# Two layers of cond-attention: one epsilon, one negation and one power -1/2 for the statistics of two layer norms

## The edit

The statistics of input t+1 and of the attention result t-2 get one tile with two halves. ScalarE adjusts both with one pair of instructions over eight columns, in the place where it adjusted the y statistics; the adjustment at the end of its step goes. GpSimd raises both to the power -1/2 in one instruction over eight columns at the head of its step, then normalises x, then y. Steps with only one of the two due work on four columns. ScalarE's instructions gain waits on the norms that read the tile before.

```diff
-        x_stat = two("x_stat", [128, G, 2])
-        x_adj = two("x_adj", [128, 2, G])
-        x_rstd = two("x_rstd", [128, G])
+        stat = two("stat", [128, 2, G, 2])
+        adj = two("adj", [128, 2, 2 * G])
+        rstd = two("rstd", [128, 2 * G])
...
-        y_stat = two("y_stat", [128, G, 2])
-        y_adj = two("y_adj", [128, 2, G])
-        y_rstd = two("y_rstd", [128, G])
...
                                       head_of[l][:, :].unsqueeze(1).broadcast_to([128, G, h])
                                       ).then_inc(R[f"shapes{l}"], 1)
 
-            def rstd(name, adj, rstd_, s):
-
-                wait(pool, name + "adj", s + 1)
-                nc.gpsimd.tensor_tensor(rstd_[:, :], adj[:, 1, :], neg_half[:, :], ALU.pow).then_inc(
-                    S[name + "rstd"], 1)
-
-            def norm(name, src, adj, rstd_, dst, s, done, *free):
-
-                wait_apart(pool, (name + "rstd", s + 1), *free)
+            def both_rstd(t, p, x_due, y_due):
+
+                wait(pool, "nadj", t + 2)
+                first, end = (0 if x_due else G), (2 * G if y_due else G)
+                nc.gpsimd.tensor_tensor(rstd[p][:, first:end], adj[p][:, 1, first:end], neg_half[:, first:end],
+                                        ALU.pow).then_inc(S["nrstd"], 1)
+
+            def norm(part, src, p, dst, t, done, *free):
+
+                wait_apart(pool, ("nrstd", t + 2), *free)
                 for i in range(G):
-                    last = nc.gpsimd.tensor_scalar(dst[:, i, :], src[:, i, :], adj[:, 0, i:i + 1], rstd_[:, i:i + 1],
-                                                   ALU.add, ALU.mult)
+                    c = part * G + i
+                    last = nc.gpsimd.tensor_scalar(dst[:, i, :], src[:, i, :], adj[p][:, 0, c:c + 1],
+                                                   rstd[p][:, c:c + 1], ALU.add, ALU.mult)
                 last.then_inc(S[done], 1)
 
-            rstd("x", x_adj[0], x_rstd[0], 0)
-            norm("x", x_now[0], x_adj[0], x_rstd[0], xn[0], 0, "xnorm")
+            both_rstd(-1, 1, True, False)
+            norm(0, x_now[0], 1, xn[0], -1, "xnorm")
             shapes(0)
 
             def body(t, m, p, n, a, b, c, d, e, extra=lambda t, point: None):
                 q = 1 - p
+                if n is not None or c is not None:
+                    both_rstd(t, p, n is not None, c is not None)
                 if n is not None:
-                    rstd("x", x_adj[q], x_rstd[q], t + 1)
-
-                    norm("x", x_now[q], x_adj[q], x_rstd[q], xn[q], t + 1, "xnorm", ("xt", t))
+                    norm(0, x_now[q], p, xn[q], t, "xnorm", ("xt", t))
                 if c is not None:
-                    rstd("y", y_adj[p], y_rstd[p], t - 2)
-
-                    norm("y", by_seq(y_sb[p][:, :]), y_adj[p], y_rstd[p], yn[p], t - 2, "z", ("zt", t - 3))
+                    norm(1, by_seq(y_sb[p][:, :]), p, yn[p], t, "z", ("zt", t - 3))
                 if a is not None:
 
                     wait_apart(pool, ("krsum", t + 1), ("ekt", t - 1))
...
                 if i == G - 1:
                     last.then_inc(S[name + "sums"], 1)
 
-            def stats_of(name, sums, stat, s, *free):
+            def stats_of(name, sums, part, p, s, *free):
 
                 wait_apart(dve, (name + "sums", s + 1), *free)
                 for i in range(G):
-                    last = nc.vector.bn_aggr(stat[:, i, :], sums[:, i, :])
+                    last = nc.vector.bn_aggr(stat[p][:, part, i, :], sums[:, i, :])
                 last.then_inc(S[name + "stat"], 1)
 
             def vec(l, v):
...
 
                 dve.wait_ge(x_now_in[s], 16)
                 sums_of("x", lambda i: x_now[s][:, i, :], x_sums[s])
-                stats_of("x", x_sums[s], x_stat[s], s)
+                stats_of("x", x_sums[s], 0, 1 - s, s, ("nadj", s - 1))
 
             first_stats(0)
 
...
                     nc.vector.reciprocal(q_rsum[q][:, :, 0:hb], b_y[:, :, 128:128 + hb]).then_inc(S["qrsum"], 1)
                 if later:
 
-                    stats_of("x", x_sums[p], x_stat[p], t + 2, ("xadj", t + 1))
+                    stats_of("x", x_sums[p], 0, q, t + 2, ("nadj", t + 1))
                 extra(t, 1)
                 if b is not None:
                     wait(dve, "qrsum", t)
...
                     wait(dve, "ynorm", t)
                     sums_of("y", lambda i: y_sb[q][:, one(i)], y_sums[q])
 
-                    stats_of("y", y_sums[q], y_stat[q], t - 1, ("yadj", t - 2))
+                    stats_of("y", y_sums[q], 1, q, t - 1, ("nadj", t + 1))
                 if e is not None:
                     wait(dve, "out", t - 3)
                     if e == 0:
...
             act.dma_start(mask0_i[:, :], mask0).then_inc(mask_in, 16)
             act.dma_start(mask1_f[:, :], mask1.rearrange("b t one -> b (t one)")).then_inc(mask_in, 16)
 
-            def adjust(name, stat, adj, s):
-
-                wait(act, name + "stat", s + 1)
-                nc.scalar.activation(adj[:, 1, :], stat[:, :, 1], ACT.Copy, bias=EPS)
-                nc.scalar.activation(adj[:, 0, :], stat[:, :, 0], ACT.Copy, scale=-1.0).then_inc(S[name + "adj"], 1)
+            def adjust(t, p, x_due, y_due):
+
+                if x_due:
+                    wait(act, "xstat", t + 2)
+                if y_due:
+                    wait(act, "ystat", t - 1)
+                wait(act, "xnorm", t if x_due else NSTEP)
+                wait(act, "z", t - 3)
+                both = stat[p][:, :, :, :].rearrange("t k b v -> t (k b) v")
+                first, end = (0 if x_due else G), (2 * G if y_due else G)
+                nc.scalar.activation(adj[p][:, 1, first:end], both[:, first:end, 1], ACT.Copy, bias=EPS)
+                nc.scalar.activation(adj[p][:, 0, first:end], both[:, first:end, 0], ACT.Copy, scale=-1.0
+                                     ).then_inc(S["nadj"], 1)
 
             def high_parts(l):
                 act.wait_ge(RL["w_gain"][l], 1)
                 nc.scalar.copy(w_hi[:, l], w_gain[:, l]).then_inc(RL["w_hi"][l], 1)
 
             high_parts(0)
-            adjust("x", x_stat[0], x_adj[0], 0)
+            adjust(-1, 1, True, False)
 
             def extra_setup(t, point):
                 if (t, point) == (0, 0):
-                    adjust("x", x_stat[1], x_adj[1], 1)
+                    adjust(0, 0, True, False)
                     act.wait_ge(R["cond_half"], 1)
                     nc.scalar.activation(cond_tanh[:, :], cond_half[:, :], ACT.Tanh).then_inc(R["cond_tanh"], 1)
                 elif (t, point) == (0, 1):
...
                     wait(act, "y", t - 2)
                     nc.scalar.activation(eq_t[q][:, :], b_q[:, :], ACT.Exp, bias=bq_col[:, b:b + 1]
                                          ).then_inc(S["eq"], 1)
-                if c is not None:
-                    adjust("y", y_stat[p], y_adj[p], t - 2)
+                if (n is not None or c is not None) and not (isinstance(t, int) and t == 0):
+                    adjust(t, p, n is not None, c is not None)
                 if d is not None:
                     wait(act, "zt", t - 2)
                     for i in range(G):
...
                         last = nc.scalar.activation(v_sb[p][:, one(i)], b_v[:, one(i)],
                                                     ACT.Copy, scale=valid[:, bass.ds(t * G + i, 1)])
                     last.then_inc(S["vs"], 1)
-                if not isinstance(t, int) or t + 2 < NSTEP:
-                    adjust("x", x_stat[p], x_adj[p], t + 2)
                 if d is not None:
                     wait(act, "u", t - 2)
                     nc.scalar.activation(tanh_t[q][:, :], u_t[q][:, :], ACT.Tanh).then_inc(S["th"], 1)
```

More of the change, by code:

```diff
@@ L64, in cond_attention @@
         spread = [sb(f"spread{l}", [G * HEADS[l], 512], F16) for l in (0, 1)]
-        neg_half = sb("neg_half", [128, G])
+        neg_half = sb("neg_half", [128, 2 * G])
         w_raw = sb("w_raw", [128, 2, 4, 128])
@@ L154, in cond_attention @@
               for n in "w_gain w_hi w_lo shift bias_ps bq_ps bq biases".split()}
-        names = ("xsums xstat xadj xrstd xnorm xt xh xl qm qmax qmaxt qmaxT qc eq k kmax kexp krsum ekn ekt ek "
-                 "v vs kv at y qrsum ynorm ysums ystat yadj yrstd z zt u th h out res dout")
+        names = ("xsums xstat nadj nrstd xnorm xt xh xl qm qmax qmaxt qmaxT qc eq k kmax kexp krsum ekn ekt ek "
+                 "v vs kv at y qrsum ynorm ysums ystat z zt u th h out res dout")
         S = {n: sem("s_" + n) for n in names.split()}
```

## The program it belongs to

```python
xn = _layernorm(x, norm_scale, norm_bias)          # (x - mu) * rsqrt(var + 1e-5) * scale + bias
q = xn @ Wq + bq;  k = xn @ Wk + bk;  v = xn @ Wv + bv
k = jnp.where(mask, -jnp.inf, k);  v = jnp.where(mask, 0.0, v)
q = jax.nn.softmax(q, axis=-1)                     # over a head's channels
k = jax.nn.softmax(k, axis=2)                      # over the tokens
attn = jnp.einsum('bhse,bhsd->bhed', k, v)
y = jnp.einsum('bhtd,bhed->bhte', q, attn)
h = _layernorm(y, ...) * (1.0 + scale) + shift     # scale, shift from cond
h = jax.nn.silu(h) @ film_out_W + film_out_b
return x + h
```

## Baseline

| what | value |
|---|---|
| time, median of 3 runs | 173.98 us (173.92 to 182.76) |
| span of the profiled execution | 172.0 us |
| its own time | not recorded apart from the three runs |
| busy: PE, PEld, DVE, ACT, POOL | 155.6, 106.1, 128.5, 111.9, 118.1 us |
| share of the chain that ended last | PE 74%, POOL 11%, issue 5%, DVE 4%, ACT 2%, DMA 2% |
| PE busy in 60 to 80, 80 to 100, 100 to 120, 120 to 140 us | 20.00 of 20.00 us in each |
| POOL busy in the same stretches | 15.03, 15.88, 16.24, 15.07 us |

### Profiler output for the unedited kernel

The page is one execution under the profiler, slowest core; times in us unless marked ns, Lnnn a source line. Parts: engine busy times, 40 slices in busy tenths (PEclk is TensorE's granted clock), DMA queues, the critical chain, the costliest instruction groups (busy, mean ns, idle before and its releaser), DMA issues.

```text
span 172.0 us, 3958 instructions
## 1 busy us (share of the span) xinstructions
PE 155.6 (90%) x1105; PEld 106.1 (62%) x1105; DVE 128.5 (75%) x445; ACT 111.9 (65%) x405; POOL 118.1 (69%) x246
## 2 busy tenths in 40 slices
PE   0778999999899999999999999999999999985861
PEld 0043668647577777767676768585858585864650
DVE  1888379796899797979796969696969685848321
ACT  2115745567887777777777777787878777783510
POOL 3387968787698959696969696969696954555300
PEclk9999999999999999999999999999999999999555
DMA  4245403404026101010101010101020202020422
GB/s 143 68 143 168 124 8 118 124 2 121 5 60 186 61 4 61 0 61 0 63 0 65 0 61 6 63 0 63 4 61 0 61 6 61 0 61 4 122 61 61
DMA packets 14803, 9.79 MB, mean 57 GB/s; under 512 B 972, under 2 KB 13376, under 8 KB 14786
## 3 DMA queue, kind: packets, MB, share of 16 engines
q1 hardware_dynamic: 14660, 9.54, 17.5%
q10 hardware_dynamic: 126, 0.04, 0.1%
HBM read 5.32 MB, written 2.10 MB: 43 GB/s over the span
## 4 chain that ended last, share of the span: by engine, by line
PE 74%; POOL 11%; issue 5%; DVE 4%; ACT 2%; DMA 2%; POOLq 0%; SPq 0%; DVEq 0%; ACTq 0%
PE b_out L771 9%; PE b_y L752 8%; PE b_kv L729 7%; PE b_v L799 5%; PE b_k L781 4%; PE b_xt L715 4%; POOL yn L315 3%; PE b_q L790 3%; POOL ekn_t L337 3%; PE b_out L709 3%; PE b_k L736 3%; PE b_k L735 3%; PE b_v L763 2%; PE b_q L744 2%; PE b_v L709 2%
## 5 line engine op out<-in xcount | busy, mean ns | idle before, releaser
L337 POOL TENSOR_SCALAR ekn_t<-ek_t,k_rsum 128x128 f32<-128x128 f32 x64 | 23.3, 381 | 17.6 <-DVE k_rsum L517 14.1
L614 ACT ACTIVATE ek_t<-b_k,k_nmax 128x128 f32<-128x128 f32 x64 | 22.6, 366 | 17.0 <-DVE k_nmax L499 16.8
L315 POOL TENSOR_SCALAR yn<-y_sb,y_adj,y_rstd 128x128 f32<-128x128 f32 x64 | 28.6, 461 | 1.9 <-issue 0.7
L315 POOL TENSOR_SCALAR xn<-x_now,x_adj,x_rstd 128x128 f32<-128x128 f32 x64 | 27.6, 445 | 2.0 <-POOL x_rstd L308 0.3
L606 ACT ACTIVATE u_t<-b_v,film_b,film_a 128x128 f32<-128x128 f32 x64 | 23.9, 457 | 2.1 <-PE b_v L799 2.1
L308 POOL TENSOR_TENSOR x_rstd<-x_adj,neg_half 128x4 f32<-128x4 f32 x16 | 16.9, 1055 | 10.9 <-ACT x_adj L561 10.9
L627 ACT ACTIVATE v_sb<-b_v,valid 128x128 f32<-128x128 f32 x64 | 18.2, 368 | 8.8 <-PE b_v L765 8.8
L308 POOL TENSOR_TENSOR y_rstd<-y_adj,neg_half 128x4 f32<-128x4 f32 x16 | 16.1, 1008 | 8.5 <-ACT y_adj L561 8.5
L771 PE MATMUL b_out<-w_raw,h_t 128*128 128x128 f32 x128 | 20.4, 307 | 0.0
L771 PEld LDWEIGHTS b_out<-w_raw,h_t 128*128 128x128 f32 x128 | 17.1, 208 | 4.0 <-issue 4.0
L752 PE MATMUL b_y<-attn,eq_t 128*128 128x144 f32 (+1 forms) x128 | 18.8, 290 | 0.8 <-DVE attn L493 0.8
(11 more groups left out here) (131 smaller groups left out, 362.7 us busy)
## 6 DMA issues: line engine op xcount, KB each, us to landing
x_now<-in_x_dram SPq DMA_DIRECT2D x8, 256.0 KB, 2.9
xs<-in_x_dram SPq DMA_DIRECT2D x8, 256.0 KB, 3.5
x_now<-xs SPq DMA_DIRECT2D x8, 256.0 KB, 2.3
out_dram<-xs SPq DMA_DIRECT2D x8, 256.0 KB, 2.2
w_raw<-in_weights_dram SPq DMA_DIRECT2D x2, 256.0 KB, 3.1
w_emb<-in_emb_w_dram SPq DMA_DIRECT2D x1, 512.0 KB, 4.0
mask_rows<-mparts SPq DMA_DIRECT2D x4, 8.0 KB, 1.9
cond_sb<-in_cond_dram SPq DMA_DIRECT2D x1, 32.0 KB, 3.3
```

The lines of the kernel that those rows point to most:

```text
L315: last = nc.gpsimd.tensor_scalar(dst[:, i, :], src[:, i, :], adj[:, 0, i:i + 1], rstd_[:, i:i + 1], ALU.add, ALU.mult)
L337: last = nc.gpsimd.tensor_scalar(ekn_t[p][:, one(i)], ek_t[p][:, one(i)], k_rsum[p][:, i:i + 1], 1.0, ALU.mult, ALU.mult)
L614: last = nc.scalar.activation(ek_t[p][:, one(i)], b_k[:, one(i)], ACT.Exp, bias=k_nmax[p][:, i:i + 1], accum_out=k_sum[p][:, i:i + 1])
```

## On the chip

The kernel now needs 7.7% more time.

| | before | after |
|---|---|---|
| time, median | 173.95 us | 187.61 us |
| ratio, 95% interval | | 1.077 (1.074 to 1.081) |
| span of the profiled execution | 172.0 us | 186.0 us |
| the profiled execution's own time | | 187.71 us |
| a step in the second half, start to start on GpSimd | 8.68 us | 9.74 us |

The changed kernel is 7.7% slower. Executions of one kernel differ by up to some per cent, so the ratios leave out those over 1.5% above the fastest of their kernel, and where few are left, the length of a step in the second half (the code's layer 1) is the better measure.

A forecast was written before the change was run, and what follows sets the result against it. The prediction took TensorE to bound the kernel at 8.68 us a step, with GpSimd close behind; 0.8 to 0.9 us more in each of 13 steps gave +11 us, so 185 us, range 175 to 189.

The forecast's parts named there:

- The loop: Transposes, query product, exponential, adjustment, power: GpSimd's work follows y_adj, uses up 1.28 us idle, and lateness repeats each step.
- at once: GpSimd's x half before the change: said to start directly behind the keys' product of the step before.
- The power's time: GpSimd's joint power, the open term P: 0.2 us a column, 1.8 us for eight columns against 1.02 before.
- The norms: GpSimd's norms beside a busier VectorE: slower, could add 0.2 us a step.
- The forecast lateness of a step: Transposes of ekn_t on TensorE: late by the power's time less 0.98 us, a step 0.8 to 0.9 us longer.
- Thirteen equal steps: Steps 2 to 14, where both norms are due: +11 us in all.
- The other side: Power stays 1.02 us, lateness vanishes in TensorE's order, shorter lists shorten first four steps: 173 us; within 2% chance 0.24.

## Afterwards

### Why the prediction was right, and where its terms were off

**The main cause.** The changed kernel took 187.61 us against 173.95 us, because ScalarE's adjustment of the x statistics moved from the end of one step to behind the query exponential of the next. GpSimd's power, norm of x, norm of y and product `ekn_t` then all follow that exponential, and the exponential follows TensorE's transposes of `ekn_t`. The loop takes 9.74 us, TensorE's own step 8.68 us. With that place alone, and nothing joined, a step took 10.32 us and the kernel 189.9 us or more. With everything joined but the adjustment at the head of ScalarE's step, and VectorE's set-up for the second layer's biases (2 us) out of its way, a step took 8.64 us and the kernel 173.63 us beside 174.41 us before (a lag of 1.37 us was left in step 14, and a drain at full clock made it good). With only that set-up moved and the adjustment left where the change put it, it took 187.17 us.

**The loop: right.** The prediction said that everything on GpSimd would follow the y adjustment, that the idle 1.28 us ahead of `ekn_t` would be used up, and that lateness repeats each step. GpSimd's idle time ahead of `ekn_t` is gone in the steps after, and 2.69 us of waiting for the joint adjustment stand ahead of the power in each. The trace after shows each link, and replacing the power by a multiplication (0.20 us instead of 1.65) brought the step back to 8.68 us and the time to 173.70 us, in one execution. One reading was a little off: the x half did not start "at once" before, but waited 0.34 to 0.40 us for its own adjustment, which doesn't touch the sum.

**The power's time: mis-sized.** The prediction scaled 0.2 us a column to 1.8 us for eight. Eight took 1.65 us where four took 1.02, so a column costs 0.16 us and about 0.4 us are fixed. The term "eight would take 1.8 us" was 0.15 us too high.

**The norms: a term left to an aside.** "Slower norms beside a busier VectorE could add 0.2 a step" stood outside the sum. The norm of x took 0.44 us more in each step, 2.16 instead of 1.72 us, and not from general business: one VectorE product (`h_t`, from `tanh_t` and `u_t`) now runs beside the fourth norm of x, where it used to start just as GpSimd fell idle. Moved to the head of VectorE's step, it let xn fall from 2.17 to 1.72 us and the step from 9.74 to 9.27 us. The forecast lateness of a step was the power's time less 0.98 us, so 0.82 us with 1.8. Corrected it is 0.82 - 0.15 + 0.44 = 1.11 us; gaps smaller than assumed take 0.05 us off, and 9.74 - 8.68 = 1.06 us was measured, against 0.8 to 0.9 forecast.

**Thirteen equal steps: wrong in shape.** The forecast was 13 times 0.85 = 11 us. Measured were 1.6 us up to step 3, 3.7 us from step 3 to step 4, 11.0 us in the next ten steps, 0.45 us back in step 15 and 1.9 us back behind it. The 3.7 us are the loop's 1.1, a product `ekn_t` that took 2.21 us beside VectorE's bias set-up (1.57 in the same step before), and TensorE at half clock behind 2.35 us of idling. The prediction had neither the set-up nor the clock. With only the set-up moved the stall was 1.55 us, and from step 3 to step 4 it took 10.89 us instead of 12.24 (8.54 before), with the granted clock at 0.78 and 0.80 from 48 to 56 us where it had been 0.50 and 0.69. So up to 1.35 of the 3.7 us hang on the set-up and what it did to the clock; yet the whole time stayed at 187.17 us, and how the 3.7 us divide stays open. What came back at the end goes with the drain, which ran mostly at half clock before and at full clock after until 180 us: the same last stretch took 9.73 us before and 7.89 after. That is read from the two traces; no run changed it alone.

**The whole.** 185 us were forecast, 187.6 came: within the range. The mechanism carried it, but the closeness is in part luck: the slower norm of x (0.44 us a step) and the stall of step 3 were missed, and a power 0.15 us a step cheaper and a drain 1.9 us shorter took part of that back.

**The other side.** The way to no loss, as forecast, was a power that stays at 1.02 us and a lateness that vanishes in TensorE's order. The power grew to 1.65 us; but even at 1.02 us, 0.63 us less, the step would be 9.74 - 0.63 = 9.11 us by this loop's sum (an estimate), still longer than 8.68; without the 0.44 us of the `h_t` collision it would be 8.67. Nor did shorter lists of ScalarE and GpSimd shorten the first steps, as that way assumed: `ekn_t` came 0.13 us later in step 1 and 1.59 us later in step 3.

### What to carry to other kernels

Joining two small operations makes both start when the later input is there; ask first what the earlier one was doing in the meantime. In a software pipeline, follow the chain from the joined operation round through every engine back to itself: where that loop is longer than the bounding engine's step, the excess is paid in every step, even if every engine's busy time falls. Where the join is wanted, bring the joined operation forward to where its later input has just come (here the adjustment at the head of the step), and look for one-off work such as set-up that stands in front of that input.

### What the runs showed of the hardware

- GpSimd's power over 128 partitions took 1.02 us for four columns and 1.65 us for eight; a multiplication of either shape took 0.20 us. So most of the power's time is the function itself, and by these two sizes about 0.4 us don't grow with the columns.
- VectorE's product of two tiles in SBUF (`h_t`) held up GpSimd beside it. The fourth of the norms of x, from the timeline after:

```profile
104.69 0.88 POOL L314 TENSOR_SCALAR xn<-x_now,adj,rstd 128x128 f32<-128x128 f32 x1
```

  The first of the four took 0.45 us. `h_t` ran from 104.47 to 105.24 us, itself stretched from 0.68 to 0.77 us. The fourth norm ended at 105.57 us, 0.33 us behind the end of `h_t`; that looks like a norm that was held until `h_t` had ended rather than one that ran slowly, but no run decides it. The power of four columns stretched too, from 1.02 to 1.56 us, in the kernel with nothing but the place changed: it started at 107.96 us, and `h_t` beside it:

```profile
107.97 0.68 DVE L509 SCALAR_TENSOR_TENSOR h_t<-tanh_t,u_t 128x512 f32<-128x512 f32 x1
```

  The Trainium skill, "SBUF — State Buffer", section "Who interferes with whom", says that a VectorE instruction with two SBUF inputs contends with a GpSimd instruction that reads SBUF and that the order of issue decides who blocks; these numbers agree: GpSimd lost 0.43 and 0.54 us, and `h_t` 0.09 us where a norm of GpSimd was already under way.
- One stall can cost more than its length. With the joint adjustment early and the set-up still ahead of its input, TensorE stood still for 2.01 us, and its granted clock was 0.54 and 0.50 in the next 8 us; one execution of that kernel with a mean granted clock of 0.998 took 177.86 us, the profiled one with 0.939 took 181.87 us. These 4.0 us hold the drain as well, which ran at a lowered clock in the profiled one (0.71 as the mean of its last 20 us); in the drain the same eight matmuls took 2.08 us at 0.50 and 1.16 us at 1.00.
